# Head of a fused transformer layer: TensorE transposes in place of DMA transposes, another order of loads and sums; body: the attention output transposed between the halves of h, its addition one chunk earlier

## The edit

In the head, the transposes of x, of the first two probability tiles, of the first attention output and of the first quantized tile go to TensorE (`e.transpose`, into PSUM bank 0) and VectorE copies them out. The loads of x move from SyncE's queue to ScalarE's, four tiles ahead of the gate weights and four behind the first two of them. The transposes of the head, the LN statistics of tiles 4 to 7 and the sums of the gate weights are interleaved anew on VectorE and ScalarE. An up weight's load is issued behind the start of the next chunk's sign. VectorE sums all of `upe_f` and whole chunks 0, 1, 3, 5 of the up weights, ScalarE chunks 2, 4, 6, and both take half of 7; they were halves of each before. The first tile's first gate products wait for their own weights only. In the body, SyncE issues the transpose of `o_bf` between those of the two halves of h, and VectorE does `x1_add` in chunk 2 and `ln1_stats` in chunk 3.

```diff
@@ tensor_prog
+        def head_transpose(n, src, blocks):
+            if n >= 2:
+                e.wait_ge(sem["lev"], n - 1)
+            for k in range(blocks):
+                inst = e.transpose(tps[n % 2][:, k * 128:(k + 1) * 128], src[:, k * 128:(k + 1) * 128], ident)
+            inst.then_inc(sem["ltr"], 1)
         e.wait_ge(sem["const"], 32)
+        for t in range(4):
+            e.wait_ge(sem["ln1"], t + 1)
+            head_transpose(t_x(t), xe_n[t], HC)
         e.wait_ge(sem["attnw"], 64)
         qkv(0, 0, pb[1][:, 0:512])
...
         scores(0, 0)
+        e.wait_ge(sem["pexp"], 1)
+        head_transpose(T_P0, p0_sb, 1)
+        e.wait_ge(sem["vones"], 1)
+        weigh(0)
+        e.wait_ge(sem["oc"], 1)
+        head_transpose(T_O0, o_bf, 1)
+        project(0)
+        for t in range(4, 8):
+            e.wait_ge(sem["ln1"], t + 1)
+            head_transpose(t_x(t), xe_n[t], HC)
...
@@ vector_prog
+        def head_copy(n, dst, cols):
+            e.wait_ge(sem["ltr"], n + 1)
+            src = tps[n % 2][:, 0:cols]
+            if len(dst.shape) == 3:
+                src = src.rearrange("p (c t) -> p c t", c=HC)
+            e.tensor_copy(dst, src).then_inc(sem["lev"], 1)
...
-        for k in range(2):
+        for k in range(4):
             e.reduce_sum(wsum[:, 16 + k:17 + k], upe_f[:, k * 2048:(k + 1) * 2048], axis=AX,
...
-        for c in range(8):
+        for c in (0, 1, 3, 5, 7):
             e.wait_ge(sem["wp%d" % c], 32)
-            e.reduce_sum(wsum[:, 20 + c:21 + c], up_f[c][:, 0:1536], axis=AX,
+            e.reduce_sum(wsum[:, 20 + c:21 + c], up_f[c][:, 0:1536 if c == 7 else 3072], axis=AX,
...
-                elif c == 2 and 8 <= i + 7 < NT:
+                elif c == 2 and i + 1 < NT:
+                    x1_add(i + 1)
+                elif c == 3 and 8 <= i + 7 < NT:
                     ln1_stats(i + 7)
-                elif c == 3 and i + 1 < NT:
-                    x1_add(i + 1)
@@ scalar_prog
-        for c in range(8):
+        for t in range(4):
+            e.dma_start(out=xe[t], in_=x_d[t * 128:(t + 1) * 128, :]).then_inc(sem["xe%d" % t], 16)
+        for c in range(2):
             e.dma_start(out=gate_f[c], in_=wg_d[c]).then_inc(sem["wp%d" % c], 16)
+        for t in range(4, 8):
+            e.dma_start(out=xe[t], in_=x_d[t * 128:(t + 1) * 128, :]).then_inc(sem["xe%d" % t], 16)
+        for c in range(2, 8):
+            e.dma_start(out=gate_f[c], in_=wg_d[c]).then_inc(sem["wp%d" % c], 16)
...
             e.activation(gate_w[c], gate_f[c], AF.Sign, bias=ng_c, saturate=False).then_inc(sem["gq"], 1)
-            e.wait_ge(sem["gq"], c + 1)
-            e.dma_start(out=up_f[c], in_=wu_d[c]).then_inc(sem["wp%d" % c], 16)
+            if c >= 1:
+                e.wait_ge(sem["gq"], c)
+                e.dma_start(out=up_f[c - 1], in_=wu_d[c - 1]).then_inc(sem["wp%d" % (c - 1)], 16)
...
@@ sync_prog
-        for t in range(8):
-            ln1_transpose(t)
-        p_transpose(0, 0)
-        o_transpose(0)
-        p_transpose(1, 0)
-        x_transpose(0)
         for i in range(NT):
             a = i + 2
             if i >= 1:
                 h_transpose(i - 1, 0)
-                h_transpose(i - 1, 1)
             if i + 1 < NT:
                 o_transpose(i + 1)
+            if i >= 1:
+                h_transpose(i - 1, 1)
```

More of the change, by code:

```diff
@@ L39 @@
             "nqsp", "x1sp", "ys0", "ys1", "ys2", "nql0", "nql1", "xdl0", "xdl1", "yd0", "yd1")
-ENG_SEMS = ("konst", "vones", "mv", "lnv", "rstd", "nbias", "ln1", "pq", "pk", "pv", "evq", "evk", "evv",
+ENG_SEMS = ("konst", "vones", "ltr", "lev", "mv", "mv1", "lnv", "rstd", "nbias", "ln1", "pq", "pk", "pv", "evq", "evk", "evv",
             "gsv", "gss", "usv", "uss", "dsv", "dss", "wtot", "wtmm", "wscale",
@@ L145, in _build @@
     junk = at("junk", 2048, FP8, S0 + 928)
+    junk_u = at("junk_u", 3072, FP8, A0 + 28736)
     nqTd = [at("nqTd0", INNER, BF16, A0), at("nqTd1", INNER, BF16, A0 + 8192)]
@@ L210, in p_uses @@
     def p_uses(a, b):
-        return sum((nblk(t) + 1 - b % 2) // 2 for t in range(a)) + b // 2
+        return sum((nblk(t) + 1 - b % 2) // 2 for t in range(2, a)) + b // 2
     def s_bank(a, b):
@@ L217, in _build, with t_x @@
     o_col = (0, 129, 258, 512)
+    tps = [pb[0].bitcast(BF16)[:, 0:1024], pb[0].bitcast(BF16)[:, 1024:2048]]
+    T_P0, T_O0, T_P1, T_XQ = 4, 5, 10, 11
+    def t_x(t):
+        return t if t < 4 else t + 2
     def qkv_group(i):
@@ L258, in qkv @@
             if part == 0:
-                e.wait_ge(sem["lnt%d" % (g % 2)], 64 * (g // 2 + 1))
+                if g >= 2:
+                    e.wait_ge(sem["lnt%d" % (g % 2)], 64 * (g // 2))
+                else:
+                    e.wait_ge(sem["lev"], t_x(4 * g + 3) + 1)
                 for k in range(HC):
@@ L311, in weigh @@
                 e.wait_ge(sem["evk"], g + 1)
+            if a <= 1:
+                e.wait_ge(sem["lev"], (T_P0, T_P1)[a] + 1)
             for b in range(nblk(a)):
-                e.wait_ge(sem["pt%d" % (b % 2)], 16 * (p_uses(a, b) + 1))
+                if a >= 2:
+                    e.wait_ge(sem["pt%d" % (b % 2)], 16 * (p_uses(a, b) + 1))
                 n = kt_in(a, b)
@@ L321, in project @@
         def project(a):
-            e.wait_ge(sem["oc"], a + 1)
-            e.wait_ge(sem["ot"], 16 * (a + 1))
+            if a == 0:
+                e.wait_ge(sem["lev"], T_O0 + 1)
+            else:
+                e.wait_ge(sem["ot"], 16 * a)
             for half in range(2):
@@ L353, in tensor_prog @@
         qkv(1, 2, acc[:, 0:512])
-        e.wait_ge(sem["vones"], 1)
-        weigh(0)
-        project(0)
         scores(1, 0)
+        e.wait_ge(sem["pexp"], 2)
+        head_transpose(T_P1, p0_sb, 2)
+        e.wait_ge(sem["xq"], 1)
+        head_transpose(T_XQ, ln1_sb, HC)
         weight_total(0)
@@ L363, in tensor_prog @@
         for i in range(NT):
-            e.wait_ge(sem["xqt"], 16 * (i + 1))
+            if i == 0:
+                e.wait_ge(sem["lev"], T_XQ + 1)
+            else:
+                e.wait_ge(sem["xqt"], 16 * i)
             a = i + 2
@@ L368, in tensor_prog @@
                 if i == 0:
-                    e.wait_ge(sem["uq"], 2 * (c + 1))
+                    e.wait_ge(sem["gq"], c + 1)
+                    e.wait_ge(sem["uq"], 2 * c + 1)
                 if n >= 2:
@@ L379, in tensor_prog @@
                              gate_w[c][:, k * 512:(k + 1) * 512], start=(k == 0), stop=(k == HC - 1))
+                    if i == 0 and k == 6:
+                        e.wait_ge(sem["uq"], 2 * c + 2)
                     inst = e.matmul(ups[n % 2], xqT(i)[:, k * 128:(k + 1) * 128], up_k(c, k),
@@ L453, in ln1_norm, with ln1_head @@
             if t == 8:
-                e.wait_ge(sem["xqt"], 16)
+                e.wait_ge(sem["ltr"], T_XQ + 1)
             else:
                 u = t - 1
-                e.wait_ge(sem["lnt%d" % (u // 4 % 2)], 64 * (u // 8) + 16 * (u % 4 + 1))
+                e.wait_ge(sem["lnt%d" % (u // 4 % 2)], 64 * (u // 8 - 1) + 16 * (u % 4 + 1))
             e.tensor_scalar(ln1_sb, xst, mv[:, 2 * col:2 * col + 1], rstd[:, col:col + 1],
                             ALU.subtract, ALU.mult).then_inc(sem["ln1"], 1)
-        def ln1_group(g):
-            if g == 1:
+        def ln1_head(t):
+            g, j = divmod(t, 4)
+            if g == 1 and j == 0:
                 e.wait_ge(sem["ln1"], 4)
-            for t in range(4 * g, 4 * g + 4):
-                e.wait_ge(sem["xe%d" % t], 16)
-                inst = mean_var(xe[t], t % 4)
+            e.wait_ge(sem["xe%d" % t], 16)
+            inst = mean_var(xe[t], j)
+            if j < 3:
+                return
             inst.then_inc(sem["mv"], 1)
@@ L469, in ln1_group, with lnT_cols @@
             e.scalar_tensor_tensor(nbias, mv[:, 0:8:2], -1.0, rstd, ALU.mult, ALU.mult).then_inc(sem["nbias"], 1)
+        def head_copy(n, dst, cols):
[4 more added lines that the diff above has]
+            e.tensor_copy(dst, src).then_inc(sem["lev"], 1)
+        def lnT_cols(t):
+            return lnT.rearrange("p (c t) -> p c t", c=HC)[:, :, (t % 4) * 128:(t % 4 + 1) * 128]
         def ln1_stats(t):
             e.wait_ge(sem["xst"], 16 * (t - 6))
-            mean_var(xst, 1)
+            mean_var(xst, 1).then_inc(sem["mv1"], 1)
         def ev_k(g, bank):
@@ L499, in combine @@
             e.wait_ge(sem["av"], a + 1)
-            if a >= 1:
-                e.wait_ge(sem["ot"], 16 * a)
+            if a == 1:
+                e.wait_ge(sem["ltr"], T_O0 + 1)
+            elif a >= 2:
+                e.wait_ge(sem["ot"], 16 * (a - 1))
             nb = nblk(a)
@@ L619, in output @@
             inst.then_inc(sem["yout"], 1)
-        ln1_group(0)
+        for t in range(4):
+            ln1_head(t)
+        for t in range(4):
+            head_copy(t_x(t), lnT_cols(t), D)
         gate_sum(0)
         ev_k(0, pb[1][:, 512:1024])
-        ln1_group(1)
+        score_max(0, 0)
```

(86 more changed lines are left out.)

## What the kernel has to compute

```python
def _layernorm(x, eps=1e-5): ...                      # over the last axis
def attn(x, Wq, Wk, Wv, Wo):                          # one head of 128, causal
    logits = (x @ Wq) @ (x @ Wk).T * 128 ** -0.5
    return softmax(where(causal, -inf, logits)) @ (x @ Wv) @ Wo
def _weight_quant(w):                                 # needs the sum over ALL of w first
    scale = 1.0 / clip(mean(abs(w)), 1e-05)
    return clip(round(w * scale), -1.0, 1.0) / scale
def _act_quant(x):
    scale = 127.0 / clip(max(abs(x), axis=-1), 1e-05)
    return clip(round(x * scale), -128.0, 127.0) / scale
def _bitlinear(x, w): return _act_quant(x) @ _weight_quant(w).T
x = x + attn(_layernorm(x), Wq, Wk, Wv, Wo)           # x: (8, 4096, 1024)
n = _layernorm(x)                                     # w_gate, w_up: (4096, 1024); w_down: (1024, 4096)
x = x + _bitlinear(silu(_bitlinear(n, w_gate)) * _bitlinear(n, w_up), w_down)
```

## The kernel as it stood

| what | value |
|---|---|
| time, median of 3 runs (lowest to highest) | 2022.5 us (2020.72 to 2023.23) |
| profiled execution: its own time / span of its slowest core | 2020.5 / 2018.9 us |
| span of the 8 cores | 2007.2 to 2018.9 us |
| TensorE matmul busy | 1550.9 us (77%) |
| VectorE / ScalarE busy | 1030.6 (51%) / 684.4 us (34%) |
| first gate product starts on TensorE (the head's end) | 214.1 us |
| last attention weight (`wo_sb`): issued, to landing | 4.36 us, 80.8 us |
| gate weights: first issue, longest to landing | 1.1 us, 65.4 us |
| TensorE busy 214 to 640 us, granted clock | 276.7 of 426 us, 0.84 |
| TensorE busy 640 to 1820 us, granted clock | 1076.8 of 1180 us, 0.95 |
| TensorE busy 1820 us to the end, granted clock | 180.1 of 198.9 us, 0.96 |

### Its profile

The page is one execution under the profiler, slowest core; times in us unless marked ns, Lnnn a source line. Parts: engine busy times, 40 slices in busy tenths (PEclk is TensorE's granted clock), DMA queues, the critical chain, the costliest instruction groups (busy, mean ns, idle before and its releaser), DMA issues.

```text
span 2018.9 us, 21930 instructions; the slowest of 8 cores (2007.2 to 2018.9 us)
## 1 busy us (share of the span) xinstructions
PE 1550.9 (77%) x7326; PEld 699.5 (35%) x7326; DVE 1030.6 (51%) x1810; ACT 684.4 (34%) x736; POOL 64.8 (3%) x120
## 2 busy tenths in 40 slices
PE   0110564755679999999998999999999999999997
PEld 0000222322234444444444444444444444344443
DVE  1147645654555555555555545555665555554410
ACT  1048744453433332333333323333333333332200
POOL 0000000000000000000000000000000000000010
PEclk9955888887789999999999999999999999999998
DMA  9937267565542333333233333333333223331341
GB/s 292 177 123 249 74 185 231 152 177 170 143 95 70 68 70 59 70 72 71 54 75 75 76 71 78 78 79 80 80 81 70 47 66 68 68 69 38 103 160 51
DMA packets 308574, 207.56 MB, mean 103 GB/s; under 512 B 282608, under 2 KB 282608, under 8 KB 304752
## 3 DMA queue, kind: packets, MB, share of 16 engines
q1 hardware_dynamic: 277408, 72.97, 20.0%
q0 software_dynamic: 19392, 66.07, 10.3%
q10 hardware_dynamic: 11664, 67.11, 9.8%
HBM read 112.26 MB, written 26.21 MB: 69 GB/s over the span
## 4 chain that ended last, share of the span: by engine, by line
PE 62%; DMA 9%; ACT 8%; DVE 6%; SPq 5%; issue 5%; DVEq 4%; ACTq 1%; POOL 0%; POOLq 0%
PE pb L337 22%; PE pb L378 17%; PE pb L380 16%; DMA oT<-o_bf 6%; ACT h_n L809 3%; SPq L1029 3%; DVEq L524 2%; DMA xe<-x 2%; DVE h_f L673 2%; SPq L988 2%; ACT h_f L866 2%; PE pb L317 1%; ACT gate_w L836 1%; PE pb L325 1%; PE pb L297 1%
## 5 line engine op out<-in xcount | busy, mean ns | idle before, releaser
L378 PE MATMUL pb<-gate_w,xqT 128*128 128x512 fp8e4 x2048 | 824.2, 402 | 83.6 <-DVE h_f L673 52.9
L380 PE MATMUL pb<-up_w,xqT 128*128 128x512 fp8e4 x1536 | 626.8, 408 | 0.0
L673 DVE SCALAR_TENSOR_TENSOR h_f<-pb,rowc,h_f 128x512 f32<-128x512 f32 x256 | 191.2, 747 | 578.1 <-ACT h_f L866 577.7
L866 ACT ACTIVATE h_f<-pb,rowc 128x512 f32<-128x512 f32 x256 | 175.9, 687 | 688.7 <-PE pb L380 652.1
L337 PE MATMUL pb<-down_w,nqT 128*128 128x512 fp8e4 x1664 | 370.9, 379 | 0.0
L378 PEld LDWEIGHTS pb<-gate_w,xqT 128*128 128x128 bf16 x2048 | 210.9, 103 | 360.4 <-issue 151.7
L380 PEld LDWEIGHTS pb<-up_w,xqT 128*128 128x128 bf16 x1536 | 159.9, 104 | 204.5 <-issue 54.1
L337 PEld LDWEIGHTS pb<-down_w,nqT 128*128 128x128 bf16 x1664 | 161.7, 98 | 191.0
L380 PE MATMUL pb<-upe_w,xqT 128*128 128x512 fp8e4 x512 | 194.0, 379 | 0.0
L675 DVE TENSOR_REDUCE mh<-h_f 128x1 f32<-128x512 f32 x256 | 175.5, 686 | 28.1 <-DVE h_f L673 1.9
L325 PE MATMUL pb<-wo_sb,oT 128*128 128x512 bf16 x64 | 28.8, 547 | 171.3 <-DMA oT<-o_bf 171.3
(11 more groups left out here) (131 smaller groups left out, 1041.6 us busy)
## 6 DMA issues: line engine op xcount, KB each, us to landing
gate_f<-wg ACTq DMA_DIRECT2D x8, 2048.0 KB, 42.4
x1b<-x POOLq DMA_DIRECT2D x31, 512.0 KB, 3.9
wdn_d<-wd ACTq DMA_DIRECT2D x30, 512.0 KB, 4.8
y<-x1b POOLq DMA_DIRECT2D x26, 512.0 KB, 2.9
xst<-x POOLq DMA_DIRECT2D x25, 512.0 KB, 4.4
up_f<-wu ACTq DMA_DIRECT2D x8, 1536.0 KB, 10.9
wdn_e<-wd ACTq DMA_DIRECT2D x24, 512.0 KB, 5.6
nqh<-nqT POOLq DMA_DIRECT2D x6, 1024.0 KB, 5.3
```

The costliest lines, as they stand in the source:

```text
L378: e.matmul(gps[n % 2], xqT(i)[:, k * 128:(k + 1) * 128], gate_w[c][:, k * 512:(k + 1) * 512], start=(k == 0), stop=(k == HC - 1))
L380: inst = e.matmul(ups[n % 2], xqT(i)[:, k * 128:(k + 1) * 128], up_k(c, k), start=(k == 0), stop=(k == HC - 1))
L673: e.scalar_tensor_tensor(hc, ups[n % 2], c1u_p[i % 2], hc, ALU.mult, ALU.mult).then_inc(sem["stt"], 1)
L866: e.activation(hc, gps[n % 2], AF.Silu, scale=c1g_p[i % 2]).then_inc(sem["silu"], 1)
```

## Expected

The prediction took TensorE to set the end. It summed 115 us (22 later tiles), 25 (first seven), 5 (last) and 30 (head) to 175 us saved, less a little for new waits: about 1855 us, range 1815 to 1910.

## On the chip

Change in run time: -10.4%.

The changed kernel takes 1811.95 us (median of 4 runs, 1811.59 to 1812.45), the kernel before 2022.87 us beside it: a ratio of 0.8958, 95% interval 0.8943 to 0.8974, or 211 us less. The direction was forecast, but 1855 us was 43 us too high, and 1811.95 lies 3 us under the range. Some executions of each of these kernels run some per cent longer because one die is granted a lower clock; the times given here are medians over the executions without that. The profiled execution took 1812.45 us; the span of its slowest core was 1810.9 us.

The account below looks back on a forecast made before the run.

Parts of the forecast that it names:

- TensorE sets the end, and waits once per tile for the attention output: Body, from 640 us on: TensorE idles for little but this wait, which shrinks from 4.2 to about 0.6 us.
- The clock stays up when the wait is gone: Body, behind the wait: about eight matmuls at the lower clock cost 1.7 us per tile, expected to go.
- The sum for a later tile: Body: some 5.3 us saved in each of 22 tiles, 115 us.
- the scores' wait for x1: Body: a 0.5 us wait, expected to go with the move of the addition.
- The first seven tiles: 25 us: First seven tiles of the body: 25 us saved, as they also wait for VectorE and down weights.
- The head, 30 us: Head: first gate product near 184 us instead of 214.1, 30 us saved.
- A little for new waits: Whole kernel: an amount without a figure, taken off the 175 us saved.
- The way to slower: Body and head: output's packets queue behind h, chunk 2 delays products, VectorE copies delay gate total; about 2040 us, chance 0.03.

## Review

### Why the prediction was right in its cause and wrong in its size

The main cause of the 211 us is the place of one small transpose in SyncE's order. With that alone put back, the changed kernel takes 1978 instead of 1812 us, 166 of the 211 us. The head is worth 27 us, and the earlier addition of x1 some 19 us. The forecast was 43 us too high, and three terms make that up: a later tile gave more than the 5.3 us summed for it (22 us over all of them), the first seven tiles gave 39 us and not 25, and the 7 us taken off for new waits were not lost. The head went the other way and gave 3 us less than forecast. The remaining 3 us are the difference between the two profiled executions and the medians.

- **TensorE sets the end, and waits once per tile for the attention output: right.** Before, this output was ready 3.7 us before SyncE issued its transpose, because SyncE first waited for the second half of h. Between the halves it goes out at once. TensorE's wait over 23 later tiles fell from 96.9 to 15.9 us, 3.5 us a tile; 3.6 was forecast.
- **The clock stays up when the wait is gone: right, its term too small.** I read it from the slow products of a single tile, 1.7 us, and that was one of the cheaper tiles. There five products behind the wait still started at the spacing of the full clock; in 15 of the 23 later tiles the two products that had waited were slow already. One such tile of the kernel before, with the same wait of 4.21 us (at full clock the two products show 0.59 us, here 1.01):

```profile
1198.27 1.01 PE L325 MATMUL pb<-wo_sb,oT 128*128 128x512 bf16 x2 [4.21 <-DMA oT<-o_bf]
1199.07 0.63 PE L378 MATMUL pb<-gate_w,xqT 128*128 128x512 fp8e4 x1
```

  In the kernel before, with TensorE kept busy by 19 unused products during the wait, 2.1 us per tile came back with no wait taken away, and the granted clock of that stretch rose from 0.95 to 1.00. The Trainium skill (TensorE: Matmul & The Clock Gate, "HAM oscillation — how this bites in real kernels") describes a kernel in which a DMA wait in each step drops the clock again, so that each step starts slow; this trace agrees for most steps, at 2.1 us a step.
- **The sum for a later tile: the step that failed.** For each later tile the forecast was 5.3 us. The terms were 3.6 us of wait, 1.7 us of clock and 0.5 us of the scores' wait for x1, which make 5.8, but the sum said 5.3: the last term was named and not added. Measured: 3.5 for the wait, 2.1 for the clock, 0.5 for x1 (with the addition put back to chunk 3, tiles 7 to 30 took 11.8 us more). That is 6.1 a tile, against 6.2 by the traces (142.3 us over 23 tiles). In place of 115 us for 22 tiles and 5 us for the last, the body gave 142.
- **"The first seven tiles: 25 us": too small, they gave 39.** I allowed less there than in a later tile (25 / 7 = 3.6 us), because these tiles also wait for VectorE and the down weights. But with SyncE's old order alone put back, tiles 0 to 7 took 39 us more, so nearly all of this gain is the place of the transpose as well. The waits of TensorE on the attention output and on VectorE in these tiles, core 7, before and then after:

```profile
PE pb L325 <- DMA oT<-o_bf: 57.2, 7, 12.4
PE pb L378 <- DVE h_f L673: 52.9, 14, 9.2
```

```profile
PE pb L420 <- DVE h_f L742: 59.1, 17, 8.9
PE pb L342 <- DMA oT<-o_bf: 21.1, 7, 5.6
```

  VectorE took back only 6 of the 36 us. Why so much could be won stands in the trace before. Here are ScalarE, VectorE, SyncE and TensorE in one of these tiles (timeline: start, duration, engine, line, operation):

```profile
333.69 2.00 ACT L809 ACTIVATE h_n<-h_f,konst 128x2048 bf16<-128x2048 f32 x1 [0.73 <-DVE h_f L608]
335.60 1.04 ACT L785 ACTIVATE wdn_e<-wdn_e 128x1024 f32<-128x1024 f32 x1
...
338.06 1.03 ACTq L778 DMA_DIRECT2D wdn_e<-wd  x2
...
339.78 1.99 ACT L809 ACTIVATE h_n<-h_f,konst 128x2048 bf16<-128x2048 f32 x1
```

```profile
336.45 0.35 DVE L515 TENSOR_SCALAR o_bf<-pb,ocols 128x128 bf16<-128x128 f32 x1
...
335.82 8.77 SPq L1029 DMA_TRANSPOSE nqT<-h_n  x2
345.18 1.28 SPq L1008 DMA_TRANSPOSE oT<-o_bf  x1
```

```profile
351.66 0.58 PE L325 MATMUL pb<-wo_sb,oT 128*128 128x512 bf16 x1 [12.38 <-DMA oT<-o_bf]
```

  ScalarE sums the down weights between the two halves of h, so the second half starts 6.1 us after the first, where it was 4.0 us in a later tile (1291.40 and 1295.35 us). SyncE stands waiting for it: the attention output is ready at 336.8 us and its transpose is issued at 345.2, 8.4 us later and not 3.7 as in that later tile. The transpose then lands 6.3 us after its issue, where the later tiles show 2.6 to 3.1 us. So TensorE waits 12.4 us and not 4.2. After the change the same tile reads:

```profile
298.81 2.00 SPq L1100 DMA_TRANSPOSE nqT<-h_n  x1
300.96 1.57 SPq L1079 DMA_TRANSPOSE oT<-o_bf  x1
304.68 2.99 SPq L1100 DMA_TRANSPOSE nqT<-h_n  x1
...
307.55 1.01 PE L342 MATMUL pb<-wo_sb,oT 128*128 128x512 bf16 x2 [5.29 <-DMA oT<-o_bf]
```

  The transpose now goes out right behind the first half's. The 5.3 us that remain are its landing, which takes 6.5 us from the issue here too; down weights are loaded at that time, but no run shows whether they are the reason.
- **The head, 30 us: right within 3.** The first Q product moved from 88.6 to 78.2 us (forecast: some 10 us), the way from there to the gate total shrank from 62.1 to 51.1 us (forecast: 51), and the way on to the first gate product from 63.3 to 57.7 us, 6 us where 8 were forecast. The 51 us had been stated as an estimate without its terms, so this hit bears out the size and not a reason. The kernel before with only the body changes took 1839.5 us, 27.5 more than the changed one; its interval is wide (0.9064 to 0.9196 of the time before), but on core 7, whose trace can be set beside that of the changed kernel, the whole difference lies ahead of the first gate product. Which of the head's changes gave how much of it was not measured. Loading x first could do no more for the first Q product, since this product then stood 43.3 us waiting for the last attention weight.
- **"A little for new waits", 7 us taken off: none came.** What follows tile 30 takes as long as before (148.5 against 147.9 us), and from tile 7 to tile 30 TensorE waits for nothing but the attention output. Only in the first tiles did an old wait grow, that on VectorE by 6 us.
- **The way to slower did not come.** The attention output's packets were not held by the first half of h for long: TensorE's remaining wait is 0.7 us per later tile (15.9 / 23). VectorE's addition in chunk 2 delayed no product between tiles 7 and 30; it took away the scores' wait.

### What to carry to other kernels

An engine that issues transfers in a fixed order holds back a ready transfer behind one that isn't; look for a small tile on TensorE's path that is done microseconds before its transfer is issued, and issue it ahead of what is still being made. Price a wait of TensorE with the slow products behind it, here 3.5 us of wait and 2.1 us of clock, over several steps and not from one: the one that I read showed 1.7 us. Read the wait of each kind of step by itself: it was 4.2 us in the later tiles and 10 to 12 us in several of the first ones.

### What the runs showed of the hardware

Where the clock falls differs between waits of the same length. In the kernel before, in a tile where TensorE had been idle for 4.2 us, the granted clock of the idle stretch was 1.00, the five products behind it still started 0.21 to 0.22 us apart, and then eight gaps of 0.37 to 0.43 us followed before the spacing fell back. In another tile, idle for 4.21 us too, the granted clock was 0.91 over the idle stretch and 0.50 from its end on, and the products behind it were slow from the first. In the changed kernel between tiles 7 and 30, products behind idle stretches of 0.2 to 1.6 us kept their spacing of 0.215 us; behind the one stretch of 2.1 us the spacing was 0.43 us for seven products:

```profile
1068.12 0.81 PE L342 MATMUL pb<-wo_sb,oT 128*128 128x512 bf16 x2 [2.14 <-DMA oT<-o_bf]
1068.72 0.63 PE L420 MATMUL pb<-gate_w,xqT 128*128 128x512 fp8e4 x1
```

Adding work made the kernel faster: 456 matmuls whose result nobody reads took 47 us off the kernel before.

The first attention weight landed sooner when x was loaded ahead of the gate weights on their queue: 33.3 us from issue to landing, against 68.3 us in the kernel before. The second gained little (69.5 against 74.3 us). The Trainium skill (DMA: Bandwidth & Descriptors, "Queues, rings and completion order") says that each DMA engine takes turns between queues by whole packets; the first weight's landing may follow from that, but no run here isolates it.
